# Three-operand VectorE steps, one-hots on ScalarE, and half of the x additions on VectorE in a two-layer routed block

### What does this kernel compute?

```
x = x + L0_ffn(L0_cond(x, cat))           # x: 64 sequences x 64 tokens x 256, f32
x = x + L1_ffn(L1_cond(x, lang))

L0_cond: einsum('bsd,bdh->bsh', x, W[cat]) + b[cat]          # 64 tables of 256x256
L0_ffn:  tanh(h @ weight @ aux_weight1 @ aux_weight2 + bias)  # 256x256 each
L1_cond: a = relu(x @ W1[lang] + b1[lang]) @ W2[lang] + b2[lang]   # 256 -> 64 -> 256, 10 languages
         layernorm(x + a) * gamma[lang] + beta[lang]
L1_ffn:  p = softmax(tokens @ router_w.T + router_b)          # 8 experts
         w, i = top_k(p, 2);  w = w / (sum(w) + 1e-10)
         out = sum_k w_k * (token @ expert_weights[i_k])
         out / clip(sum(w), 1e-10) * (1 + sum(w) * 1e-10)
```

### Which lines change?

Small VectorE steps that were `tensor_tensor`, `tensor_scalar` or a copy become `scalar_tensor_tensor` on the same sizes, with constants read from a new tile `kc`. The gates lose two steps. The one-hots are built by ScalarE from group 2 on, and a third one (`oh_pair`, 128x256) is built per group, so that b1 enters `aT` in one product with F32R operands of 128 output rows where there were two with f32 operands and 64 rows each. The additions of x to x1T are made by VectorE from group 4 on. ORDER is a new list.

```diff
+DVE_X1 = GROUPS // 2
+ACT_HOT = 2
 ...
 ORDER = """
 ...
-out 3 3 | out 4 0 | add 7 1 | out 4 1 | bT 2 11 | bst 2 8 | add 7 2 | out 4 2 | cmb 3 1 | gat 5 0 | out 4 3
-out 7 1 | by 2 9 | out 5 0 | cmb 3 2 | out 5 1 | add 7 3 | out 7 2 | bst 2 9 | add 7 4 | gat 5 1 | gat 5 2
-cmb 3 3 | by 2 10 | out 5 2 | by 2 11 | gat 5 3 | add 7 5 | gat 6 0 | cmb 4 0 | gat 6 1 | out 5 3 | y 7 3
 ...
+cmb 3 1 | gat 5 0 | bst 2 9 | cmb 3 2 | by 2 10 | cmb 3 3 | by 2 11 | cmb 4 0 | out 2 0 | add 7 0 | out 2 1
+add 7 1 | add 7 2 | y 7 0 | cmb 4 1 | add 7 3 | bld 2 11 | y 7 1 | y 7 2 | gat 5 1 | gat 5 2 | out 2 2 | out 2 3
 ...
@@ TensorE, aT_(g)
-                pe.wait_ge(pool_ohl, g + 1)
+                if g < ACT_HOT:
+                    pe.wait_ge(pool_ohp, g + 1)
+                    pe.wait_ge(pool_ohl, g + 1)
+                else:
+                    pe.wait_ge(act_ohl, 2 * (g - ACT_HOT + 1))
 ...
-                for j in range(PAIR):
-                    mm(here[j * HID:(j + 1) * HID, :, :], tabs[:, 3 * D:TAB].bitcast(F32),
-                       oh_lang[g % 2][:, :, :].bitcast(F32).rearrange("p (t j) s -> p t j s", j=PAIR)[:, :, j, :],
-                       start=True, stop=False, skip_group_check=True)
+                mm(here, tabs[:, 3 * D:TAB], oh_pair[g % 2][:, :, :], start=True, stop=False, skip_group_check=True)
@@ ScalarE
+            def onehot_cat(g):
+                if g < ACT_HOT:
+                    return
+                act.wait_ge(mm_h0, HALVES * (g - 1))
+                fn(oh_cat[g % 2][:, :, :], spread(is_cat, g, GB), ACT.Copy).then_inc(act_ohc, 1)
+
+            def onehot_lang(g):
+                if g < ACT_HOT:
+                    return
+                act.wait_ge(mm_gb, TILES * (g - 1))
+                fn(oh_lang[g % 2][:, :, :], spread(is_lang, g, GB), ACT.Copy).then_inc(act_ohl, 1)
+                fn(oh_pair[g % 2][:, :, :], spread(is_pair[:, 0, :], g, TILES), ACT.Copy).then_inc(act_ohl, 1)
@@ VectorE
+            def two(to, a, b, op):
+                return stt(to, a, 1.0, b, ALU.mult, op)
 ...
-                if g == 0:
-                    dve.wait_ge(ld_a[0], A_LOADS)
-                    dve.wait_ge(act_th, K2)
-                    tt(x1T[:, 1, :], x1T[:, 1, :], xT_sb[0][:, 1, :], ALU.add).then_inc(x1T_done, 1)
+                if g == 0 or g >= DVE_X1:
+                    dve.wait_ge(ld_a[g % 2], A_LOADS * uses(g, 2))
+                    for m in range(1 if g == 0 else 0, K2):
+                        dve.wait_ge(act_th, K2 * g + m + 1)
+                        tt(x1T[:, m, :], x1T[:, m, :], xT_sb[g % 2][:, m, :], ALU.add).then_inc(x1T_done, 1)
@@ VectorE, one pair of steps from count and one from ycal
-                seq(ts(n0[:, :], c, 1.0 / P, 0.49609375, ALU.mult, ALU.add))
+                seq(stt(n0[:, :], c, 1.0 / P, round_up.broadcast_to([P, E]), ALU.mult, ALU.add))
 ...
-                seq(tt(v1[:, 0:n4, :], v1[:, 0:n4, :], over(shift[:, :]), ALU.mult))
+                seq(two(v1[:, 0:n4, :], v1[:, 0:n4, :], over(shift[:, :]), ALU.mult))
```

More of the change, by code:

```diff
@@ L48 @@
 G4 = max(len(part) for part in PARTS) * TILES
-HEAD = P + 1 + TILES * E
-TAB = 3 * D + HID
+HEAD = P + 3 + TILES * E
+TAB = 3 * D + PAIR * HID
+PROWS = 26
 TAIL = K2 + 1 + K2 * 32
@@ L64 @@
 ORDER = """
[L65 to L94, removed]
@@ L110 @@
-y 7 13 | y 7 14 | cmb 6 2 | add 7 15 | gat 6 3 | y 7 15 | cmb 6 3
+prepare | ldx 0 | ldw 0 | ld_rest | ldx 1 | select | ldw 1 | ld2 0 | zero 0 | ld_we | ld2 1 | zero 1 | ldx 2
+ldw 2 | ld2 2 | ldw 3 | ld2 3 | ldx 3 | ldw 4 | ld2 4 | combine1 | h0 0 0 | ad 0 0 | h0 0 1 | ohc 0 | ad 0 1
+ohl 0 | h0T 0 | ohc 1 | ad 0 2 | combine2 | x1T 0 | ad 0 3 | h0 1 0 | x1 0 | aT 0 | ad 1 0 | z 0 | ldx 4 | ltri
+we 0 | ohl 1 | h0 1 1 | nb 0 | h0T 1 | gb 0 0 | zs 0 | ldw 5 | ad 1 1 | we 1 | x1T 1 | gb 0 1 | ohc 2 | ohc 3
@@ new lines @@
+ad 1 2 | ad 1 3 | gb 0 2 | gb 0 3 | xnT 0 | aT 1 | x1 1 | lgT 0 | z 1 | ad 2 0 | nb 1 | ad 2 1 | zs 1 | h0 2 0
+lg 0 | h0 2 1 | gb 1 0 | rank 0 | scat 0 0 | h0T 2 | ad 2 2 | gb 1 1 | exp 0 | gb 1 2 | x1T 2 | ad 2 3
+scat 0 1 | scat 0 2 | gb 1 3 | ohl 2 | xnT 1 | bld 0 0 | bld 0 1 | scat 0 3 | aT 2 | lgT 1 | x1 2 | lg 1 | exp 1
+z 2 | rank 1 | ad 3 0 | nb 2 | ohl 3 | scat 1 0 | ad 3 1 | gates 0 | ad 3 2 | h0 3 0 | scat 1 1 | zs 2 | h0 3 1
+gb 2 0 | h0T 3 | scat 1 2 | gb 2 1 | we 2 | ad 3 3 | gb 2 2 | x1T 3 | gb 2 3 | ohl 4 | count 0 | xnT 2
@@ new lines @@
+scat 1 3 | ldx 5 | aT 3 | x1 3 | lgT 2 | ohc 4 | z 3 | ereg 0 0 | we 3 | scat 2 0 | scat 2 1 | nb 3 | zs 3
+h0 4 0 | lg 2 | h0 4 1 | gb 3 0 | exp 2 | bT 0 0 | gb 3 1 | bld 0 2 | h0T 4 | rank 2 | gb 3 2 | ad 4 0 | bT 0 1
+by 0 0 | ad 4 1 | gb 3 3 | x1T 4 | ad 4 2 | bT 0 2 | ad 4 3 | by 0 1 | xnT 3 | ohc 5 | aT 4 | ohl 5 | scat 2 2
+bT 0 3 | lgT 3 | x1 4 | bst 0 0 | scat 2 3 | bst 0 1 | bld 0 3 | by 0 2 | z 4 | nb 4 | scat 3 0 | lg 3 | bst 0 2
+h0 5 0 | bT 0 4 | zs 4 | h0 5 1 | ad 5 0 | gb 4 0 | by 0 3 | gb 4 1 | scat 3 1 | zero 2 | exp 3 | gb 4 2 | h0T 5
@@ new lines @@
+bst 0 3 | ldx 6 | rank 3 | ad 5 1 | ad 5 2 | gb 4 3 | bld 0 4 | bld 0 5 | by 0 4 | bT 0 5 | scat 3 2 | bst 0 4
+ohc 6 | x1T 5 | scat 3 3 | ad 5 3 | by 0 5 | ycal 0 | ldw 6 | xnT 4 | bT 0 6 | aT 5 | lgT 4 | x1 5 | bld 0 6
+bst 0 5 | lg 4 | bT 0 7 | z 5 | by 0 6 | ohc 7 | ohl 6 | rank 4 | scat 4 0 | nb 5 | bT 0 8 | ad 6 0 | bld 0 7
+zs 5 | h0 6 0 | exp 4 | scat 4 1 | bst 0 6 | by 0 7 | ld2 5 | scat 4 2 | ld2 6 | gb 5 0 | bld 0 8 | gb 5 1
+bT 0 9 | scat 4 3 | by 0 8 | gb 5 2 | gb 5 3 | bT 0 10 | count 1 | ad 6 1 | h0 6 1 | by 0 9 | ad 6 2 | bst 0 7
@@ new lines @@
+bst 0 8 | h0T 6 | ad 6 3 | by 0 10 | bst 0 9 | gat 0 0 | bld 0 9 | xnT 5 | bT 0 11 | ohl 7 | bst 0 10 | x1T 6
+lgT 5 | by 0 11 | ereg 1 0 | bld 0 10 | bT 1 0 | lg 5 | gat 0 1 | bst 0 11 | x1 6 | aT 6 | ad 7 0 | by 1 0
+bT 1 1 | z 6 | cmb 0 0 | gat 0 2 | bT 1 2 | gat 0 3 | nb 6 | zs 6 | ldw 7 | h0 7 0 | ad 7 1 | h0 7 1 | bld 0 11
+ycal 1 | gat 1 0 | exp 5 | gb 6 0 | gb 6 1 | rank 5 | gat 1 1 | bT 1 3 | by 1 1 | ad 7 2 | gb 6 2 | bst 1 0
+by 1 2 | gb 6 3 | bT 1 4 | gat 1 2 | scat 5 0 | h0T 7 | scat 5 1 | ldx 7 | cmb 0 1 | ad 7 3 | xnT 6 | bst 1 1
@@ new lines @@
+scat 5 2 | scat 5 3 | cmb 0 2 | bld 1 0 | by 1 3 | bT 1 5 | scat 6 0 | scat 6 1 | bld 1 1 | lgT 6 | by 1 4
+lg 6 | bst 1 2 | scat 6 2 | bst 1 3 | bT 1 6 | bld 1 2 | x1T 7 | by 1 5 | rank 6 | bT 1 7 | aT 7 | gates 1
+bst 1 4 | by 1 6 | cmb 0 3 | bT 1 8 | exp 6 | bst 1 5 | x1 7 | scat 6 3 | by 1 7 | z 7 | bst 1 6 | bst 1 7
+bT 1 9 | bT 1 10 | bld 1 3 | by 1 8 | count 2 | bst 1 8 | bT 1 11 | nb 7 | by 1 9 | gat 1 3 | by 1 10 | bst 1 9
+bst 1 10 | bT 1 12 | zs 7 | cmb 1 0 | cmb 1 1 | bT 1 13 | cmb 1 2 | gat 2 0 | by 1 11 | bT 1 14 | bld 1 4
@@ new lines @@
+bst 1 11 | by 1 12 | bT 1 15 | bld 1 5 | by 1 13 | bld 1 6 | bst 1 12 | ld2 7 | cmb 1 3 | bst 1 13 | gat 2 1
+bld 1 7 | by 1 14 | bT 2 0 | bld 1 8 | gb 7 0 | bst 1 14 | by 1 15 | bst 1 15 | out 0 0 | gb 7 1 | bT 2 1
+bld 1 9 | out 0 1 | ereg 2 0 | bT 2 2 | gates 2 | bld 1 10 | out 0 2 | bld 1 11 | by 2 0 | bld 1 12 | gat 2 2
+bld 1 13 | gat 2 3 | bld 1 14 | gat 3 0 | gb 7 2 | bT 2 3 | gat 3 1 | bld 1 15 | by 2 1 | gb 7 3 | bst 2 0
+by 2 2 | ycal 2 | bst 2 1 | bT 2 4 | out 0 3 | xnT 7 | bld 2 0 | bT 2 5 | bst 2 2 | by 2 3 | gat 3 2 | bld 2 1
@@ new lines @@
+bld 2 2 | bld 2 3 | cmb 2 0 | bT 2 6 | cmb 2 1 | bld 2 4 | out 1 0 | bld 2 5 | by 2 4 | bst 2 3 | bst 2 4
+by 2 5 | cmb 2 2 | bst 2 5 | bT 2 7 | lgT 7 | cmb 2 3 | out 1 1 | out 1 2 | by 2 6 | bld 2 6 | lg 7 | by 2 7
+bT 2 8 | exp 7 | bT 2 9 | gate 7 | by 2 8 | bld 2 7 | bst 2 6 | gat 3 3 | bst 2 7 | out 1 3 | cmb 3 0 | bst 2 8
+bld 2 8 | bld 2 9 | bT 2 10 | split 7 | gat 4 0 | gat 4 1 | gat 4 2 | bld 2 10 | gat 4 3 | by 2 9 | bT 2 11
+cmb 3 1 | gat 5 0 | bst 2 9 | cmb 3 2 | by 2 10 | cmb 3 3 | by 2 11 | cmb 4 0 | out 2 0 | add 7 0 | out 2 1
@@ new lines @@
+add 7 1 | add 7 2 | y 7 0 | cmb 4 1 | add 7 3 | bld 2 11 | y 7 1 | y 7 2 | gat 5 1 | gat 5 2 | out 2 2 | out 2 3
+y 7 3 | out 3 0 | add 7 4 | out 3 1 | y 7 4 | out 3 2 | bst 2 10 | add 7 5 | y 7 5 | y 7 6 | cmb 4 2 | out 7 0
+y 7 7 | out 3 3 | bst 2 11 | out 4 0 | y 7 8 | out 4 1 | y 7 9 | cmb 4 3 | out 4 2 | y 7 10 | out 4 3 | add 7 6
+out 7 1 | out 5 0 | out 5 1 | cmb 5 0 | y 7 11 | out 7 2 | add 7 7 | add 7 8 | add 7 9 | y 7 12 | y 7 13
+gat 5 3 | cmb 5 1 | out 5 2 | add 7 10 | out 5 3 | cmb 5 2 | cmb 5 3 | gat 6 0 | add 7 11 | gat 6 1 | add 7 12
@@ L111 @@
+out 6 0 | out 6 1 | gat 6 2 | out 6 2 | cmb 6 0 | cmb 6 1 | add 7 13 | y 7 14 | out 7 3 | add 7 14 | out 6 3
+cmb 6 2 | gat 6 3 | add 7 15 | y 7 15 | cmb 6 3
 """
@@ L131, in build @@
         ident, rowmod = head_in[:, 0:P], head_in[:, P:P + 1]
-        rank_sb = head_in[:, P + 1:P + 1 + TILES * E].rearrange("p (t e) -> p t e", t=TILES)
+        row_of = [head_in[:, P + 1 + j:P + 2 + j] for j in range(PAIR)]
+        rank_sb = head_in[:, P + 3:P + 3 + TILES * E].rearrange("p (t e) -> p t e", t=TILES)
         tail_in = sb("tail_in", [P, TAIL])
@@ L143, in build @@
         is_lang = sb("is_lang", [P, B])
```

(109 more changed lines are left out.)

51 lines of the change are left out of this document (21 added, 30 removed).

### What did one profiled run look like?

How to read it: one execution, slowest core, us unless ns; L and a number is a source line. 1 busy time by engine, 2 the same in 40 slices (tenths; PEclk the granted TensorE clock), 3 DMA queues, 4 the chain that set the end, 5 groups by cost and what they waited for, 6 DMA issues and landing times.

```text
span 285.8 us, 6492 instructions
## 1 busy us (share of the span) xinstructions
PE 244.9 (86%) x1923; PEld 197.5 (69%) x1923; DVE 190.2 (67%) x575; ACT 132.9 (47%) x296; POOL 151.7 (53%) x163
## 2 busy tenths in 40 slices
...
GB/s 207 375 275 359 312 358 179 177 369 227 248 300 136 186 360 212 375 366 347 289 151 166 241 141 227 298 256 207 240 237 263 299 274 309 290 253 189 130 183 42
DMA packets 52314, 71.86 MB, mean 251 GB/s; under 512 B 7204, under 2 KB 38692, under 8 KB 52280
## 3 DMA queue, kind: packets, MB, share of 16 engines
...
HBM read 46.64 MB, written 24.77 MB: 250 GB/s over the span
## 4 chain that ended last, share of the span: by engine, by line
PE 46%; DVE 13%; DMA 13%; POOL 10%; issue 7%; ACT 6%; SPq 1%; ACTq 0%; POOLq 0%; DVEq 0%
POOL w_cat L956 7%; PE bank L488 7%; DMA w_cat<-yg,yidx 7%; PE bank L682 5%; PE bank L684 4%; PE bank L683 4%; DMA yg<-y_sb 4%; PE bank L662 3%; PE bank L561 3%; PE bank L511 2%; DMA w_cat<-L0W 2%; PE bank L575 2%; PE bank L499 2%; PE bank L513 2%; PE bank L512 2%
## 5 line engine op out<-in xcount | busy, mean ns | idle before, releaser
L956 POOL DMA_INDIRECT w_cat<-yg,yidx x56 | 55.8, 997 | 33.1 <-DMA yg<-y_sb 16.9
L938 POOL DMA_INDIRECT xg<-xn,xidx x56 | 56.2, 1004 | 22.2 <-issue 14.6
L682 PE MATMUL bank<-we_hi,xd_hi 128*128 x154 | 46.5, 302 | 2.2 <-DVE xd_lo L1222 1.1
L684 PE MATMUL bank<-we_hi,xd_lo 128*128 x154 | 43.3, 281 | 0.0
L683 PE MATMUL bank<-we_lo,xd_hi 128*128 x154 | 43.3, 281 | 0.0
L919 POOL TENSOR_TENSOR x1T<-x1T,xT_sb 128x512 f32<-128x512 f32 x15 | 18.9, 1278 | 33.8 <-ACT x1T L786 33.7
L1222 DVE TENSOR_TENSOR xd_lo<-bank,xd_hi 128x512 fp32r<-128x512 f32 (+1 forms) x40 | 26.7, 668 | 14.3 <-ACT xd_hi L845 14.2
L488 PE MATMUL bank<-w_cat,xT_sb 128*64 128x256 f32 x256 | 35.4, 399 | 0.0
L859 ACT ACTIVATE y_sb<-bank 128x512 f32<-128x512 f32 (+1 forms) x40 | 23.3, 583 | 21.9 <-PE bank L684 20.7
L845 ACT ACTIVATE xd_hi<-bank 128x512 fp32r<-128x512 f32 (+1 forms) x40 | 23.4, 584 | 21.4 <-PE bank L684 11.9
L682 PEld LDWEIGHTS bank<-we_hi,xd_hi 128*128 128x128 f32 x154 | 29.0, 188 | 3.7 <-issue 3.3
...
## 6 DMA issues: line engine op xcount, KB each, us to landing
...
```

The source lines that it names most:

```text
L682: mm(here, hi, w_hi, start=(c == 0), stop=False)
L684: last = mm(here, lo, w_hi, start=False, stop=(c == K2 - 1))
L938: nc.gpsimd.indirect_dma_start(out=xg[:, :], out_offset=bass.IndirectOffsetOnAxis(ap=xidx[:, g, c, t:t + 1], axis=0), in_=xn[g % 2][:, t, ...
L956: nc.gpsimd.indirect_dma_start(out=ga[k % GRING][:, c, :], out_offset=None, in_=yg[p][:, :], in_offset=bass.IndirectOffsetOnAxis(ap=yidx[: ...
```

### How fast was the old version?

| | |
|---|---|
| time, median of 3 | 287.75 us (286.86 to 287.8) |
| profiled execution | 287.67 us, span 285.8 us, granted clock 0.972 |
| busy: PE, DVE, ACT, POOL | 244.9 (86%), 190.2 (67%), 132.9 (47%), 151.7 us (53%) |
| chain that ended last | PE 46%, DVE 13%, DMA 13%, POOL 10%, issue 7%, ACT 6% |
| scatters (L938) and gathers (L956) on POOL | 56 of 1004 ns and 56 of 997 ns |
| one-hots on POOL (L900, L908) | 8 of 635 ns and 8 of 608 ns |
| x1T split by DVE (L1015), 128x512 | 16 of 684 ns |

### What did the forecast say?

TensorE bounds until about 250 us, then part 2's gathers after its last store; 2.4 us on the chain plus 2 us of TensorE, little from the list: 287.75 - 4.4, rounded to 283 us, range 275.5 to 290.5.

### Did it help?

The kernel now needs 0.71% less time.

The changed kernel took 286.23 us (median of 20; before 287.77 us, median of 20), a ratio of 0.9929 with a 95% interval of 0.9903 to 0.9956: 0.7% faster, about 2.0 us, less than half of the 4.8 us that were forecast. Medians are over all executions, and differ by 1.5 us here, while ratios compare fast ones alone: six of the changed kernel's 20 were slow, 287.86 to 290.01 us at a mean granted clock of 0.956 to 0.965, where the others had 0.965 to 0.983. The profiled execution of the changed kernel took 288.02 us, 1.8 us above the median, at a clock of 0.956, so what its trace shows after 230 us is read with that in mind.

What follows compares the result with a forecast made beforehand.

Steps and rivals of the forecast that it cites:

- GpSimd's relief: GpSimd loses eight additions, 10.2 us, and six groups of one-hots, about 7.5 us; scatters come forward, x1T's wait shortens by little.
- The step that failed first: Tiny VectorE steps, product with shift and first count step, wait for GpSimd's scatters; three-operand forms save about 2.4 us on chain.
- the long small steps: VectorE: product with shift averages 1273 ns against 236 for the same shape; one count's first step takes 2.60 us on the chain.
- shortens the wait for x1T by little: Moving additions off GpSimd helps this wait little, since the same addition took 1089 ns on VectorE against 1278 on GpSimd.
- The b1 product, 2 us of TensorE: The b1 product drops from 32 instructions, 5.2 us, to 8 of perhaps 0.4 us, saving 2 us of TensorE.
- the gathers can start earlier: New list puts dense products behind part 2's last expert tile, so its gathers start earlier; little more gain from the list.
- The other side: Half of 17.7 us taken over by VectorE and ScalarE delays TensorE's splits, new list adds waits: about 292 us; slower, chance 0.23.

### Why was the prediction right in direction and wrong in size?

**What moved the time: work taken off GpSimd.** With the changed code under the old list, the kernel took 0.9888 of the time before (0.9851 to 0.9925). With the additions and one-hots put back on GpSimd there, and the new steps, shorter gates and b1 product kept, it took 0.999 (0.9953 to 1.0027), each against the kernel before on the same chip. Besides one stage's place in the list, only the moved work differs, so it is worth about 1%, 2.9 us, give or take 0.5% by the two intervals; the rest of the code alone is worth nothing measurable. The prediction had it the other way round: it said that GpSimd's relief would shorten little and put the whole gain on the steps and the product. So the direction came out right for another reason than the one given. The runs don't separate how the moved work pays: by VectorE steps that are no longer held up, or by GpSimd coming sooner to its scatters.

**The step that failed first: that the long small steps wait for GpSimd's scatters and that three-operand forms avoid these waits, 2.4 us.** They are waits for GpSimd, but in the main for its additions and one-hots, and the form doesn't matter. A count step of 8 columns took 2.59 us as a tensor-scalar operation and 2.62 us as a three-operand one, each over GpSimd's two additions of 2.50 us. With steps, gates and product alone changed, the product with shift still took 3.66 us in three-operand form. With only the additions of groups 4 to 7 moved, that product averaged 260 ns in its old two-operand form (1273 before), and the count step beside group 3's additions, still on GpSimd, stayed at 2.60 us. Moving these additions alone gave 0.9959 (0.993 to 0.9988). A scatter's part in such a step is small: the longest one began 0.49 us before the first addition, beside a scatter. The Trainium skill, page "SBUF — State Buffer", section "Who interferes with whom", says that a VectorE instruction with two SBUF inputs contends with a GpSimd instruction that reads SBUF, and not with one that only writes it, and that the later of the two is blocked in full. The 2.62 us agree in part: the constants of the new forms come from a tile in SBUF, so such a step has two SBUF inputs, and it ended as the additions ended. But it is recorded as beginning 0.07 us before the first addition and was held over both, so this trace doesn't show which came later; and the tensor-scalar step, held just as long, has only one SBUF input.

**A price was taken from a row that was itself a wait.** The addition on VectorE was priced at 1089 ns from its single execution before, and so seemed hardly better than GpSimd's 1278 ns. That execution lay beside one of GpSimd's one-hots and held such a wait (timeline before):

```profile
25.75 0.60 POOL L908 CAST oh_lang<-is_lang 128x512 fp32r<-128x512 f32 x1
25.81 1.09 DVE L1022 TENSOR_TENSOR x1T<-x1T,xT_sb 128x512 f32<-128x512 f32 x1 [3.42 <-ACT x1T L786]
```

In the changed kernel nine of them average 690 ns, about half of GpSimd's time. So the reason given for "shortens the wait for x1T by little" was wrong. That the wait itself had little to give was right: before, TensorE's matmuls sat idle for GpSimd's x1T for only 1.0 us in all.

**The b1 product, 2 us of TensorE: right as busy time, not as time saved.** It fell from 5.2 to 2.9 us, 2.3 us where 2 were forecast. But steps, gates and this product together gave 0.1% with an interval of 0.4% either way. TensorE is busy for most of the span, yet 2.3 us less of its work did not shorten the median measurably; which wait took their place was not traced.

**The new list: "the gathers can start earlier" was a wrong reading of the end.** The prediction had the end hang on part 2's last store. Before, part 2's first gather was 0.31 us behind the one ahead of it and waited for no store: that store had landed 2.4 us earlier. The end was set by part 1's last store, behind which GpSimd issues its last 40 gathers one after the other, most of them 1.25 us apart. From the first of these gathers to the end of the span passed 61.1 us before, 61.0 us with only the additions moved, 60.9 us with only steps, gates and b1 product changed, and 61.0 us with the changed code under the old list. Under the old list the changed code pulls the start of this run from 224.71 to 220.48 us, and in these traces the span follows, 285.8 to 281.5 us. With the new list the run started at 221.28 us but took 64.7 us, as part 2's last store kept GpSimd waiting for 3.77 us; this execution lay 1.8 us above the changed kernel's median. Ahead of that, TensorE had waited for splits of expert operands on VectorE, 5.1 us in all (0.8 us under the old list), and its granted clock had fallen to half. That these waits delayed the store is argued, not shown. So the list brought none of the gain, and it suits only the moved work: the code of before took 332.63 us under it. Whether it gives back the 0.4% between 0.9929 and 0.9888 is not settled, as the intervals overlap. Moving two combinations behind the splits, to mend this, gave 0.9899 (0.9851 to 0.9947) with a wait of 1.21 us for part 2's last store and a run of 62.2 us, but 6.3 us of waits for splits, so it did not bear out that these waits are the cause.

**The other side**, 292 us by new work falling between the splits that feed TensorE, did not come: the slowest of the 20 executions took 290.01 us, though the waits for splits under the new list are of that kind.

**What stays open:** of the 1.1% that the changed code gives under the old list, 0.4% is the additions alone; the remaining 0.7% came with the one-hots on ScalarE added to the rest, but the one-hots were not moved alone. The form of the steps may be worth something under the new list (0.9967 without it, 0.9929 with it), which the overlapping intervals do not decide. What the 2.4 us of the count step are worth is not known either, since that step stayed at 2.59 to 2.62 us in every run under the old list.
